# A two-layer graph kernel: new first steps and loads, fewer waits, the adjacency check from row maxima, another order in the last groups

**Profile.** How to read it: one execution, slowest core, us unless ns; L and a number is a source line. 1 busy time by engine, 2 the same in 40 slices (tenths; PEclk the granted TensorE clock), 3 DMA queues, 4 the chain that set the end, 5 groups by cost and what they waited for, 6 DMA issues and landing times.

```text
span 125.8 us, 3227 instructions
## 1 busy us (share of the span) xinstructions
PE 112.1 (89%) x786; PEld 93.6 (74%) x794; DVE 104.3 (83%) x599; ACT 104.3 (83%) x377; POOL 89.5 (71%) x217
## 2 busy tenths in 40 slices
PE   6978999999999999999999999999999997788400
PEld 2456878889897989898989898989898976554200
DVE  2526385889999899999999999999999997879871
ACT  4135378999998999999999999999999996997250
POOL 6314734666799979696969696969696966498680
PEclk9999999999999999999999999999999999999995
DMA  3999999999925352202020202020202020002214
GB/s 78 289 336 369 404 415 404 411 400 414 353 99 122 133 139 72 83 8 83 0 86 0 83 5 83 0 89 5 86 0 83 0 86 5 0 0 86 83 63 150
DMA packets 8103, 17.64 MB, mean 140 GB/s; under 512 B 796, under 2 KB 2940, under 8 KB 8084
## 3 DMA queue, kind: packets, MB, share of 16 engines
q1 hardware_dynamic: 6532, 13.14, 28.5%
q0 software_dynamic: 1440, 4.19, 10.5%
q10 hardware_dynamic: 112, 0.10, 0.3%
HBM read 13.24 MB, written 4.19 MB: 139 GB/s over the span
## 4 chain that ended last, share of the span: by engine, by line
PE 66%; DVE 9%; POOL 7%; ACT 6%; DMA 4%; issue 3%; SPq 1%; DVEq 0%; POOLq 0%; ACTq 0%
PE ps_hg L364 19%; PE ps_o L375 10%; PE ps_w L425 9%; PE ps_m L413 9%; PE ps_hg L368 5%; PE ps_t L386 5%; PE ps_t L393 4%; DMA att_in<-att_weights 4%; PE ps_o L406 3%; DVE z_sb L768 3%; DVE stats L775 2%; POOL rstd L965 2%; POOL out_sb L943 2%; ACT yT_sb L575 1%; DVE minus_sb L759 1%
## 5 line engine op out<-in xcount | busy, mean ns | idle before, releaser
L364 PE MATMUL ps_hg<-whg,x_sb 128*128 128x256 f32 x128 | 33.5, 384 | 0.0
L943 POOL TENSOR_SCALAR out_sb<-z_sb,neg,rstd 128x128 f32<-128x128 f32 x57 | 25.3, 453 | 3.0 <-POOL rstd L965 3.0
L556 ACT ACTIVATE e_sb<-minus_sb,negmax 128x128 f32<-128x128 f32 x64 | 25.0, 411 | 0.0
L364 PEld LDWEIGHTS ps_hg<-whg,x_sb 128*128 128x128 f32 x128 | 22.2, 194 | 2.4 <-ACT whg L546 0.6
L977 POOL TENSOR_TENSOR rstd<-arg,neg_half 128x4 f32<-128x4 f32 (+1 forms) x17 | 18.7, 1104 | 6.1 <-DVE arg L735 6.1
L965 POOL TENSOR_TENSOR rstd<-arg,neg_half 128x4 f32<-128x4 f32 (+1 forms) x17 | 16.8, 987 | 8.2 <-DVE arg L789 8.0
L599 ACT ACTIVATE wh_sb<-ps_w,rstd 128x130 f32<-128x130 f32 x62 | 17.9, 376 | 1.6 <-POOL rstd L977 1.4
L375 PEld LDWEIGHTS ps_o<-vals_sb,adj_f 128*128 128x128 f32 x124 | 16.3, 191 | 2.6 <-issue 0.4
L413 PE MATMUL ps_m<-wh_sb,eT_sb 128*128 128x128 f32 x124 | 17.5, 284 | 0.5 <-ACT eT_sb L569 0.5
L550 ACT ACTIVATE gate_sb<-ps_hg 128x256 f32<-128x256 f32 x32 | 12.3, 387 | 6.8 <-PE ps_hg L368 6.0
L768 DVE SCALAR_TENSOR_TENSOR z_sb<-y_sb,y_scale,ps_m 128x128 f32<-128x128 f32 x62 | 17.4, 342 | 0.1
(11 more groups left out here) (102 smaller groups left out, 206.0 us busy)
## 6 DMA issues: line engine op xcount, KB each, us to landing
x_sb<-x_both SPq DMA_DIRECT2D x14, 512.0 KB, 15.7
out<-out_sb SPq DMA_DIRECT2D x15, 256.0 KB, 2.0
adj_f<-adj POOLq DMA_DIRECT2D x6, 512.0 KB, 7.4
x_sb<-x_both SPq DMA_DIRECT2D x3, 256.0 KB, 7.2
adj_f<-adj POOLq DMA_DIRECT2D x2, 256.0 KB, 6.4
adj_f<-adj POOLq DMA_DIRECT2D x1, 384.0 KB, 4.1
att_in<-att_weights SPq DMA_DIRECT2D x1, 257.0 KB, 5.3
x_sb<-x_both SPq DMA_DIRECT2D x2, 128.0 KB, 4.1
```

The costliest lines, as they stand in the source:

```text
L364: nc.tensor.matmul(ps_hg[p][:, i, :], x_sb[:, a.first + 2 * p + i, 1, :], whg[:, :], start=(i == 0), stop=False)
L556: last = nc.scalar.activation(e_sb[:, d.half, i, :], minus_sb[:, d.half, i, :], ACT.Exp, bias=negmax[:, d.half, i:i + 1], scale=-1.0, accu ...
L943: last = nc.gpsimd.tensor_scalar(out_sb[:, e.ring, i, :], z_sb[:, e.ring, i, :], neg2[:, e.ring, i:i + 1], rstd2[:, e.ring, i:i + 1], ALU. ...
```

**Starting point.**

| | us |
|---|---|
| time, median of 3 (lowest to highest) | 127.79 (127.61 to 128.22) |
| the profiled execution's own time | 127.65 |
| its span in the trace | 125.8 |
| TensorE busy (products) | 112.1 (89%) |
| VectorE busy | 104.3 (83%) |
| ScalarE busy | 104.3 (83%) |
| GpSimd busy | 89.5 (71%) |

**Task.**

```python
# first layer; adj == 1 is relation 1, relations 2..40 are the other two directions
h = x @ W_loop.T; g = h @ Wg_loop.T
vals = (h + b_loop) * sigmoid(g + bg_loop)
y = layernorm(x + relu((adj.T == 1) @ vals + (messages of relations 2..40)))
# second layer
Wh = y @ W.T
e = leaky_relu((Wh @ a1)[:, None] + (Wh @ a2)[None, :], 0.2)
e = where(adj == 0, -inf, e)
out = layernorm(y + softmax(e) @ Wh)        # rows without neighbours give 0
```

**Patch.**

- Loads: the loop weights come in two pieces; x of the first two groups comes from an array of its own (`x_first`, contiguous per partition) into a buffer of its own, its rows after the attention weights. The biases come as four rows into a cleared buffer, and only after GpSimd has cleared it. The first adjacency load is issued ahead of GpSimd's small clears, the third after the attention weights; later ones are issued one step later. The selectors are loaded by GpSimd with conversion to bf16, instead of an f32 load and a GpSimd copy.
- First steps: 7 warm products instead of 8; the biases are multiplied by a matrix of 0.5 and the split takes four VectorE steps instead of six; the factor 0.5 of the gate is in the weights. In step 1 the second half of the group's gate products comes first; the small attention product moves from step 0 to step 1; in step 2 the sum over neighbours comes ahead of the gate products.
- Check: ScalarE's activation per group is gone. The zero mask is 1 - adj, the row maxima of the logits of all graphs are kept, and their minimum is compared with a floor at the end.
- Waits that others imply are removed on all engines.
- Order: on VectorE `scale_y` and the first variance come ahead of the second `values`; on GpSimd all of a group's outputs come last in the step.
- Last groups: another order on each engine; ScalarE writes the outputs of p and q and two graphs of r (before: q), GpSimd one graph of r and one of t (before: p, two graphs of r and one of t), VectorE one graph of r and one of t.

```diff
 def h_g(a, p):
-    wait_reuse(pe, s[f"vals_ready{p}"], a, 1, ("done", "done1")[p])
+    if p == 0 and a.index != 1:
+        wait_reuse(pe, s["vals_ready0"], a, 1)
...
 def body(a, b, c, d, e):            # TensorE
+    if c.opening:
+        aggregate(b)
     if a.live:
         pe.wait_ge(s_x[a.index], a.loads)
-        h_g(a, 0)
-    if b.live:
...
+        h_g(a, halves_of(a)[0])     # halves_of: (1, 0) for group 1
+    if b.live and not c.opening:
         aggregate(b)
-    if a.live and a.n == G:
-        h_g(a, 1)
-    if a.opening:
+    if b.opening:
         pe.wait_ge(s_w2, 16)
         nc.tensor.matmul(ps_m[:, 0, 0:2], watt_sb, a_sb, start=True, stop=True).then_inc(s_acols, 1)
+    if a.live and a.n == G:
+        h_g(a, halves_of(a)[1])
...
 # loads of the sync engine
-sp.dma_start(loop_in[:, :], loop_weights).then_inc(s_w0, 16)
-load(1, first, s_x[0])
-load(1, second, s_x[1])
-load(0, first, s_x_rows[0])
+sp.dma_start(loop_in[:, 0:2 * D], loop_weights[:, 0:2 * D]).then_inc(s_w0, 16)
+sp.dma_start(loop_in[:, 2 * D:3 * D], loop_weights[:, 2 * D:3 * D]).then_inc(s_wT, 16)
+for e in (Group(0), Group(1)):
+    sp.dma_start(x_head[:, 1, e.graphs], x_first[:, 1, e.graphs, :]).then_inc(s_x[e.index], 16)
 sp.dma_start(att_in[:, 0:4 * D + 2], att_weights).then_inc(s_w2, 16)
-load(0, second, s_x_rows[1])
-sp.dma_start(sel_f[:, :, :, :], selectors.rearrange("r (c b n) -> r c b n", c=2, b=G)).then_inc(s_w3, 16)
+sp.dma_start(x_head[:, 0], x_first[:, 0]).then_inc(s_x_rows, 16)
...
 # GpSimd, first steps
+nc.gpsimd.memset(bias_in[:, :], 0.0).then_inc(s_bias_zero, 1)
+load_adjacency(0)
...
+load_adjacency(1)
 pool.wait_ge(s_w2, 16)
 nc.gpsimd.tensor_copy(ident_bf[:, :], ident).then_inc(s_ident, 1)
 nc.gpsimd.tensor_scalar(masked_ident[:, :], ident, MASKED, 1.0, ALU.mult, ALU.mult).then_inc(s_ident, 1)
+load_adjacency(HEAD)
 pool.wait_ge(s_sel_zero, 1)
-pool.wait_ge(s_w3, 16)
-nc.gpsimd.tensor_copy(sel[0:TERMS, :, :, :], sel_f[:, :, :, :]).then_inc(s_sel, 1)
+nc.gpsimd.dma_start(sel[0:TERMS, :, :, :], selectors.rearrange("r (c b n) -> r c b n", c=2, b=G))\
+    .then_inc(s_sel, 16)
...
 # ScalarE, body and last groups
-if a.live and not a.again:
-    over(a)
...
     exponentials(t, range(t.n))
+    finished(p, range(G), 1)
     copy_eT(t)
-    over(t)
...
+    finished(q, range(G), 2)
+    shift_by(r, range(1, 3))
+    finished(r, range(1, 3), 3)
...
 # GpSimd, last groups
     second_power(r)
     may_finish(r)
-    finished(r, range(2)).then_inc(s["out_ready"], 1)
+    finished(r, range(1)).then_inc(s["out_ready"], 1)
     second_power(t)
```

More of the change, by code:

```diff
@@ L27 @@
 LEAST = 0.5
-WARM_PRODUCTS = (8, 1)
+WARM_PRODUCTS = (7, 1)
+HEAD = 2
+HEAD_GRAPHS = sum(SIZES[:HEAD])
 DRAIN = 4
-SHARED = 2
 PARTS = 3
@@ L66, with halves_of @@
 NOBODY = Group(None)
+def halves_of(a):
+    return (1, 0) if a.index == 1 else tuple(range(a.halves))
 def wait_reuse(engine, semaphore, e, n, count="done"):
@@ L74, in wait_reuse, with main_pass @@
         engine.wait_ge(semaphore, counts[count])
-def main_pass(body, after=None):
+def main_pass(body):
     for k in range(GROUPS - 1):
         body(*[Group(k - age) for age in range(AGES)])
-        if after:
-            after(k)
 def last_groups():
@@ L211, in gnn_kernel, with x_rows, x_turned @@
         spare_wh = ps_t0[:, :, :].rearrange("p b n -> p (b n)")[:, 0:2 * (D + 2)].rearrange("p (b d) -> p b d", b=2)
+        def x_rows(b):
+            return x_head[:, 0, b.graphs] if not b.again and b.index < HEAD else x_sb[:, b.graphs, 0, :]
+        def x_turned(a, i):
+            return x_head[:, 1, a.first + i] if not a.again and a.index < HEAD else x_sb[:, a.first + i, 1, :]
         def drained(e, back):
@@ L239, in gnn_kernel @@
         s_x = [sem(f"x_in{i}") for i in range(GROUPS)]
-        s_x_rows = [sem(f"x_rows_in{i}") for i in range(2)]
+        s_x_rows = sem("x_rows_in")
         s_adj = [sem(f"adj_in{i}") for i in range(len(CHUNKS))]
@@ L274, in free_slot, with all_stored @@
                     engine.wait_ge(s_stored[e.ring], 16 * (e.index // RING))
[L276 to L279, removed]
+        def all_stored(engine):
+            for ring in range(RING):
+                engine.wait_ge(s_stored[ring], 16 * len(range(ring, GROUPS, RING)))
         block = ctx.enter_context(nc.Block())
@@ L284, in _ @@
         def _(sp):
-            def load(which, e, semaphore):
-                sp.dma_start(x_sb[:, e.graphs, which], x_both[:, e.graphs, which * D:(which + 1) * D]).then_inc(semaphore, 16)
-            first, second = Group(0), Group(1)
-            sp.dma_start(loop_in[:, :], loop_weights).then_inc(s_w0, 16)
-            load(1, first, s_x[0])
-            load(1, second, s_x[1])
-            load(0, first, s_x_rows[0])
+            sp.dma_start(loop_in[:, 0:2 * D], loop_weights[:, 0:2 * D]).then_inc(s_w0, 16)
+            sp.dma_start(loop_in[:, 2 * D:3 * D], loop_weights[:, 2 * D:3 * D]).then_inc(s_wT, 16)
+            for e in (Group(0), Group(1)):
+                sp.dma_start(x_head[:, 1, e.graphs], x_first[:, 1, e.graphs, :]).then_inc(s_x[e.index], 16)
             sp.dma_start(att_in[:, 0:4 * D + 2], att_weights).then_inc(s_w2, 16)
-            load(0, second, s_x_rows[1])
-            sp.dma_start(sel_f[:, :, :, :], selectors.rearrange("r (c b n) -> r c b n", c=2, b=G)).then_inc(s_w3, 16)
-            for g in range(2, GROUPS):
+            sp.dma_start(x_head[:, 0], x_first[:, 0]).then_inc(s_x_rows, 16)
+            for g in range(HEAD, GROUPS):
                 e = Group(g)
@@ L300, in _ @@
                 e = Group(g)
[L301 to L305, removed]
-                else:
-                    sp.wait_ge(s["out_ready"], e.done)
+                late = g - (GROUPS - DRAIN)
+                if late < 0:
+                    sp.wait_ge(s["out_ready"], e.done)
+                elif late < 2:
+                    sp.wait_ge(s["last_out_ready"], late + 1)
+                else:
+                    sp.wait_ge(s["out_ready"], e.done - 2)
+                    sp.wait_ge(s["out_rest_ready"], late - 1)
+                    sp.wait_ge(s["last_out_ready"], 3)
                 sp.dma_start(out[:, e.graphs, :], out_sb[:, e.ring, 0:e.n]).then_inc(s_stored[e.ring], 16)
@@ L310, in _ @@
             some = sp.value_load(flag_sb[0:1, 0:1], min_val=0, max_val=N)
-            for ring in range(RING):
-                sp.wait_ge(s_stored[ring], 16 * len(range(ring, GROUPS, RING)))
+            all_stored(sp)
             with sp.If(some > 0):
@@ L367, in h_g @@
                     pe.wait_ge(s_bias, BIAS_STEPS)
-                nc.tensor.matmul(ps_hg[p][:, :, :], pick_bf[:, :], both_biases, start=False, stop=True)\
+                nc.tensor.matmul(ps_hg[p][:, :, :], half_bf[:, :], both_biases, start=False, stop=True)\
                     .then_inc(s[f"hg_ready{p}"], 1)
             def aggregate(b):
-                vals_ready(pe, b)
+                if b.again or b.index < 2:
+                    pe.wait_ge(s["vals_ready0"], b.done)
+                    if b.n == G:
+                        pe.wait_ge(s["vals_ready1"], b.done1)
+                    if b.again:
+                        pe.wait_ge(s["one_ready"], b.done - GROUPS)
+                    else:
+                        pe.wait_ge(s_adj[b.chunk], 16)
+                        wait_reuse(pe, s["y_ready"], b, 1)
+                elif b.index == GROUPS - 1:
+                    pe.wait_ge(s["vals_ready0"], b.done)
+                else:
+                    pe.wait_ge(s["minus_ready"], b.back(2).done)
                 for i in range(b.n):
@@ L471, in drain @@
                 h_g(t, 0)
[L472 to L474 removed]
                 aggregate(r)
[L476 removed]
                 aggregate(t)
+                rows(q)
+                masks(q)
                 turn_y(r)
[L479 removed]
+                turn_e(p)
+                logits(q)
                 turn_y(t)
[L481 to L483 removed]
                 transform(r)
                 transform(t)
[L486 removed]
                 mix(p)
+                rows(r)
                 masks(r)
[L489 removed]
                 logits(r)
[L491 removed]
                 rows(t)
                 masks(t)
[L494 removed]
+                turn_e(q)
                 wait_reuse(pe, s["z_ready"], q, 1, "all_graphs")
                 mix(q)
[L497 removed]
+                logits(t)
                 turn_e(r)
@@ L539, in _ @@
         def _(act):
[L540 to L543, removed]
+            act.wait_ge(s_bias_zero, 1)
+            act.dma_start(bias_in[0:128:32, :], loop_biases).then_inc(s_w1, 16)
+            act.wait_ge(s_const, 1)
+            nc.scalar.activation(act_warm[:, :], ones_f[:, :], ACT.Tanh)
+            act.wait_ge(s_wT, 16)
             nc.scalar.mul(whg[:, 0:D], wT_sb, 0.5).then_inc(s_half, 1)
             act.wait_ge(s_product, 1)
-            nc.scalar.copy(whg[:, D:2 * D], ps_o[:, 0, :]).then_inc(s_whg, 1)
+            nc.scalar.mul(whg[:, D:2 * D], ps_o[:, 0, :], 0.5).then_inc(s_whg, 1)
```

(89 more changed lines are left out.)

194 lines of the change are left out of this document (82 added, 112 removed).

**Effect.** The kernel now needs 2.3% less time.

The changed kernel takes 124.8 us: 0.977 of the kernel before, with a 95% interval of 0.9742 to 0.9799, and 127.75 us as the median before. This ratio takes only executions within 1.5% of the fastest of their kernel, 7 of 20 of the changed one, and over all 20 the medians are 126.11 us (124.10 to 129.28) after and 127.75 us (127.34 to 130.99) before, a ratio of 0.987.

A forecast was written before the change was run, and what follows sets the result against it. TensorE was taken to bound the middle, which keeps its length. 127.79 less 1.4 (head) and 0.9 (tail) gave 125.5 us; 0.1 for fewer middle waits made it 125.4, 8 in 10 between 123.8 and 126.9.

The forecast's parts named there:

- head: Start of the kernel: TensorE's waits for loads and a copy shrink, 1.4 us in all, limit near 1.9.
- middle: From 60 to 105 us: TensorE-bound with the same products, length kept within a few tenths; 0.1 us allowed for fewer waits.
- tail: Last groups: a shorter VectorE wait and an earlier final rsqrt and store, 0.9 us in all.
- the split weights: Before the first gate product: loop weights loaded in two pieces and one warm product fewer return about 0.3 us.
- the attention weights' wait: Early TensorE idling of 0.60 us plus a 0.38 us product: second-group product fills it, small product moves; about 0.8 us.
- the third wait: Early TensorE wait of 0.46 us for the copy of the turned y: should halve through reordering and no ScalarE adjacency pass.
- The way to the other side: Third step: selectors land 4 us later, TensorE stalls about 2.5 us; with a delayed last mix about 128.5 us; slower 0.04.
- VectorE's wait for the steep step: Last groups: VectorE's 0.72 us wait for ScalarE, which becomes lighter and reordered; 0.5 us counted.
- the last rsqrt: Last groups: GpSimd writes one graph fewer, so this and the last store begin about 0.4 us sooner.

**Why the prediction was right in its sum and wrong in its parts.**

The forecast was 125.4 us, with a range of 123.8 to 126.9; measured were 124.8 us (0.977 of 127.75), and 126.11 us as the median of all 20 executions. The parts were head 1.4, middle 0.1, tail 0.9 us. The traces give 0.60, 1.45 and 0.85. The main cause of the faster time is the middle, 1.45 of 2.9 us, which the forecast had set near zero; the largest single part is one needless wait that TensorE no longer has ahead of its mix products, 0.76 us.

- **Middle: the step that failed.** It said that TensorE has the same products per group and is busy for 43.95 of 45 us, so that the stretch keeps its length, with 0.1 us allowed for fewer waits. The products are the same, but a step fell from 6.35 to 6.28 us, and one late step of 6.75 us went. With the single wait ahead of the mix products put back, one that had been satisfied about 3 us earlier, the mix took 1.02 us again in place of 0.96, and the 12 steps 76.16 us in place of 75.40: 0.76 us. With GpSimd's old order put back, four steps took 26.01 us in place of 25.16, because the split of the attention terms again stood behind outputs and an adjacency load of 0.65 us; in the kernel before that had cost 0.40 us near 40 us. The run with GpSimd's old order puts back the order, the place of the load and two waits at once, and does not part them. With ScalarE's check put back the 12 steps took only 0.2 us more (75.62 us), all of it in the first of them, so that ScalarE hardly ends this stretch, as forecast, and dropping the check is the smallest part. The Trainium skill, "Perfetto Trace Analysis", section "Identifying Dependency Chains", says that an instruction that waits on several engines may have separate semaphore instructions put ahead of it with the further conditions. The traces agree in time: two waits, 1.02 us, one wait, 0.96 us; they don't show the extra instruction itself.
- **Head: two of three terms came, and part was lost again.** It counted 0.3 us for the split weights, 0.8 for the attention weights' wait and 0.25 for the third wait. The first gate products began 0.42 us sooner (5.70 to 5.28 us), and by the first transform 1.07 us were won (12.22 to 11.15 us), near the first two terms together. With the second group's gate products in their old order and the small product back in the first step TensorE did wait for the attention weights, 2.47 us in an execution in which these came late, so the mechanism is shown and its size is not. The third term was wrong: the wait for the copy of the turned y stayed, 0.46 to 0.47 us. In both kernels that copy stands on ScalarE behind a gate activation (0.38 and 0.39 us) and a copy of weights (0.26 us), which the change left there. Then 0.47 us were lost again by the fourth step (0.60 us left), 0.32 of it in a new stop for the selectors.
- **The way to the other side came in part.** It was that the selectors land late and stop TensorE for up to 2.5 us. They did land late: 0.32 us of stop in the profiled execution after, and between 0.76 and 2.02 us in the five other variants that keep the load where the change put it. In one of these a stop of 2.02 us was followed by about 3.4 us at a granted clock of 0.50, the lower of the two levels (1.2 GHz), a cost that the forecast did not have; the fourth step began 2.9 us later than in the changed kernel. That execution, which also had the old order of the last four groups, took 128.95 us, near the 128.5 of the forecast's other side. With the load moved ahead, the stop was gone, and with it no time, as the attention weights were late in that execution. In the kernel before the selectors were ready at 12.35 us, and no such stop stood there. The head of the changed kernel thus hangs on one chain: attention weights, two GpSimd copies, an adjacency load, the selectors' load, its landing in 6.5 to 7.2 us. That chain's spread is a part of why its times spread from 124.1 to 129.3 us; that it is all of it was not shown.
- **Tail: right in size, the parts partly so.** VectorE's wait for the steep step fell by 0.49 us (0.5 counted), and the last rsqrt follows the one before it 0.43 us sooner (0.4 counted). More was won: from the last group's gate products to the rsqrt ahead of the last one 1.03 us, and to the issue of the last store 1.45 us (22.2 to 20.8 us), and 0.6 us was given back behind it (2.8 to 3.4 us). With the old order of the last four groups the tail took 25.04 us, against 24.16 with the new and 25.01 before, so the order, with the outputs and the few waits that went with it, makes it, not the missing check. Which of these parts wins most was not separated.

The sum was 0.6 us short of the measured gain because a missing 1.35 us in the middle met 0.8 us too much in the head. That the two misses nearly cancel is luck.

**What to carry to other kernels.**

A TensorE that reads as busy through a whole step may still lose time to a needless wait: the 0.06 us stood inside the time of the mix products and not as idle time. Compare the length of one step, part by part, before taking a stretch as fixed. A wait that another implies isn't always free on the engine that bounds the kernel: here one was worth 0.06 us each time, and the others nothing that could be seen. In a step of a helping engine, what the bounding engine waits for belongs ahead of loads and outputs, and a small load that is needed early is better not issued behind a wait for another load: here moving it took the stop away, though the time did not fall, as another load then came late.

**What the runs showed of the hardware that was not expected.**

- One satisfied semaphore wait ahead of eight mix products on TensorE lengthened their share of the chain from 0.96 to 1.02 us, in every step looked at, though it had been satisfied about 3 us before. The other redundant waits that the change took from TensorE left no such mark: the remaining parts of a step are equal in both chains within 0.02 us.
- The selectors' load, 48 KB, landed 6.5 to 7.2 us after its issue in the changed kernel and the variants that issue it behind an adjacency load, and in 3.9 us when it was issued at 2.8 us ahead of one. The Trainium skill, "DMA: Bandwidth & Descriptors", section "Anatomy of one DMA — SWDGE (gpsimd) path", has a fit of about 2.0 us plus the bytes at 436 GB/s for one transfer; for 48 KB that is an estimate of 2.1 us. The traces here show 1.8 to 5.1 us more. The DMA engines moved 214 GB/s in the stretch of the early load and 382 to 402 GB/s in those of the late ones, so the place behind another load and the heavier traffic are not told apart.
- The attention weights, issued at 2.6 us by the sync engine, were there at about 7.0 us in one execution and only at 8.5 to 9.1 us in five of six others of nearly the same kernel. One profile of a head that is bound by loads is a sample, not a value.
- The granted clock of TensorE, 1.00 until then, was 0.50 (the lower level, 1.2 GHz) from about 18 to 21.4 us in the one execution in which TensorE had stood still for 2.02 us from 15.17 us on and, behind 0.7 us of products, for 0.45 us more. Eight transform products took 2.10 us there against 1.16. In the executions with stops of 1.02, 1.17 and 1.66 us at the same place the clock stayed at 1.00.
